# Graph matrix build and first layer joined in one program, with wide count blocks and later turning

**Trace summary.** One profiled execution on the slowest core, in us unless ns is written; L12 is line 12 of the kernel. 1 busy time (PEld: TensorE's weight loads), 2 busy tenths in 40 slices (PEclk: granted clock), 3 DMA queues, 4 the chain that ended last, 5 costly groups with the idle time before them and its releaser, 6 DMA issues. The chain is left out here.

```text
span 1047.1 us, 13884 instructions
## 1 busy us (share of the span) xinstructions
PE 809.2 (77%) x4042; PEld 603.9 (58%) x4043; DVE 625.0 (60%) x1192; ACT 249.9 (24%) x430; POOL 206.2 (20%) x147
## 2 busy tenths in 40 slices
PE   0777678781479999999987248997899949989296
PEld 0333333330357777676755137886677739989174
DVE  2878898881333476775673523223688876656853
ACT  0233333331002121212112233422200013225510
POOL 1025434510322022222120210000134320030000
PEclk9989999995589898989995668998899979999699
DMA  3555555423400000000000043002200001000023
GB/s 115 149 128 131 114 118 121 106 56 81 133 0 1 1 0 0 0 0 1 1 0 1 10 136 139 1 0 70 71 0 0 0 0 48 14 1 1 0 78 118
DMA packets 26325, 50.84 MB, mean 49 GB/s; under 512 B 9017, under 2 KB 15391, under 8 KB 26291
## 3 DMA queue, kind: packets, MB, share of 16 engines
q1 hardware_dynamic: 23691, 42.09, 15.4%
q10 hardware_dynamic: 2600, 8.32, 2.3%
HBM read 23.09 MB, written 8.33 MB: 30 GB/s over the span
## 5 line engine op out<-in xcount | busy, mean ns | idle before, releaser
L355 PE MATMUL B<-right,left 125*128 125x512 bf16 (+2 forms) x639 | 142.5, 361 | 43.8 <-DVE right L290 32.6
L290 DVE TENSOR_SCALAR right<-iota_h,record 125x1250 bf16<-125x1250 f16 (+1 forms) x213 | 120.7, 567 | 0.0
L355 PEld LDWEIGHTS B<-right,left 125*128 125x128 bf16 (+1 forms) x639 | 56.7, 101 | 105.8 <-issue 58.1
L284 DVE SCALAR_TENSOR_TENSOR left<-iota_h,record 125x128 bf16 (+3 forms) x213 | 77.3, 363 | 30.0 <-PE B L355 28.7
L1056 PE MATMUL A<-CTf,high 125*128 125x512 f32 (+1 forms) x240 | 62.1, 369 | 37.3 <-DVE low L1183 27.1
L215 POOL TENSOR_TENSOR parts<-parts 128x1024 f32<-128x1024 f32 x8 | 53.3, 6657 | 114.5 <-DMA parts<-block_out 114.5
L1305 PE MATMUL Z<-W1h,agh 128*125 128x512 f32 x160 | 64.9, 406 | 11.5 <-DVE W1l L1388 6.7
L419 ACT ACTIVATE block_out<-B 128x1250 f32<-128x1250 f32 x40 | 48.5, 1212 | 98.3 <-PE B L379 98.3
L1833 PE MATMUL H<-qT_high,guT_high 128*128 128x250 f32 (+1 forms) x240 | 69.0, 287 | 1.6 <-DVE qT_low L1503 1.6
L629 PE MATMUL Y<-WT_high,xT_high 128*125 128x512 f32 x160 | 67.7, 423 | 1.4 <-DVE xT_low L887 1.4
L1056 PEld LDWEIGHTS A<-CTf,high 125*128 125x128 f32 x240 | 41.4, 200 | 46.0 <-DVE low L1183 27.9
(11 more groups left out here) (233 smaller groups left out, 1622.7 us busy)
## 6 DMA issues: line engine op xcount, KB each, us to landing
parts<-block_out SPq DMA_DIRECT2D x96, 128.0 KB, 2.6
counts<-block_out SPq DMA_DIRECT2D x40, 156.2 KB, 2.4
X<-in_x ACTq DMA_DIRECT2D x10, 500.0 KB
out<-X SPq DMA_DIRECT2D x10, 500.0 KB
ct_dram<-ct_stage ACTq DMA_DIRECT2D x10, 312.5 KB
w1raw<-in_L_gnn_W SPq DMA_DIRECT2D x6, 512.0 KB, 3.6
CT<-ct_dram SPq DMA_DIRECT2D x2, 1250.0 KB
CT<-in_L_ffn_w_gate SPq DMA_DIRECT2D x1, 1536.0 KB, 6.6
```

What stands on the lines that cost most here:

```text
L284: dve.scalar_tensor_tensor(left[:, slot, :].rearrange("p a (k d) -> p (a k) d", k=4), iota_h[:, bass.ds(WIN * b, WIN)].unsqueeze(1).broadc ...
L290: return dve.tensor_scalar(right[:, slot, :].rearrange("p a d -> p (a d)"), iota_h[:, 0:N], record[:, bass.ds(t, 1), 1:2].rearrange("p a k ...
L355: ins = pe.matmul(out[:, at:at + size], lhs, right[:, slot, at:at + size].rearrange("p a d -> p (a d)"), start=start, stop=stop)
```

**Old kernel.**

| what | from the page or the trace of before |
|---|---|
| busy share of the span | PE 77%, VectorE 60%, ScalarE 24%, GpSimd 20% |
| granted TensorE clock, mean | 0.895 |
| first work on the edges (VectorE) | 19.77 us |
| two edge groups on TensorE (6 matmuls of up to 512 columns) | 1.22 us |
| TensorE turning of one chunk of counts, the last | 2.54 us |
| issue of the first layer's loads, SP queue | 252.32 to 272.48 us |
| first pair on VectorE: statistics, normalising, remainders | 2.47, 1.53, 4 x 0.68 us |
| starts of the first layer's first products | 0.43 us apart, from 284.9 us on 0.23 |

**Computes.**

```python
W = zeros((1024, 1024)).at[dst, src].add(edge_weight)   # from the edge list
x = x + layernorm(x) @ W.T + bias                       # first graph layer
x = x + moe_ffn(layernorm(x))                           # sigmoid encoder, router, 8 experts, decoder
# graph convolution: A[d, s] = edges s->d, plus one self loop each; deg = row sums of A
x = x + relu(dinv * (A @ (dinv * (layernorm(x) @ W1))) + b1)
x = x + quantised_ffn(layernorm(x))
```

**Patch.** The two programs become one, without the barrier between them. Rows 0 to 1023 stay 32 narrow blocks; rows 1024 to 1249 become two wide blocks of up to 128 rows that hold counts alone, copied straight to the tile that is turned. A chunk of counts is turned after four further blocks. The host passes the edge lists laid out by partition as well as `dst` in order, and the table of group ranges comes from them on VectorE and TensorE. The first pair's normalisation stands among the last blocks; the last two turnings stand between the first layer's first products. The first layer's weight loads wait for the last weight split, for their SBUF was used by the build; the degrees are read back behind them. `out` is stored by halves of 512 columns. Only the core of the diff is shown; what is not shown is moved unchanged or renamed.

```diff
+            sp.dma_start(rows[:, :, :], dst_rows.rearrange("(h q k) -> q h k", h=2, k=P)).then_inc(rows_landed, 16)
+            sp.dma_start(cols[:, 0], dst).then_inc(edges_in, 16)
+            sp.dma_start(cols[:, 1], src).then_inc(edges_in, 16)
...
+            sp.wait_ge(block_copied, BANDS + 2)
+            sp.dma_start(deg_dram[0:WIN * NARROW].rearrange("(b p) -> p b", p=WIN), degrees[0:WIN, 0:NARROW],
+                         allow_slow_non_contiguous=True).then_inc(deg_out, 16)
+            sp.dma_start(deg_dram[WIN * NARROW:BLOCKS * WIN].rearrange("(b p) -> p b", p=128), degrees[:, NARROW:BANDS],
+                         allow_slow_non_contiguous=True).then_inc(deg_out, 16)
+            sp.wait_ge(w_split, WCH + 2)
             loads = []
...
+            load(lnbr[:, :], row(ln_b, D), sem=shift_in)
...
+            sp.wait_ge(deg_out, 32)
+            sp.dma_start(deg[:, :], deg_dram[0:N].rearrange("(t p) -> p t", p=P),
+                         allow_slow_non_contiguous=True).then_inc(deg_in, 16)
+            sp.wait_ge(deg_in, 16)
...
+            with pool.Fori(0, WCH // 2 - 1) as g:
+                for par in range(2):
+                    sum_parts(g, par)
+            sum_parts(WCH // 2 - 1, 0)
+            inverse_root(0, 1).then_inc(rstd_ready[0], 1)
+            sum_parts(WCH // 2 - 1, 1)
+            pool.wait_ge(w_split, WCH + 2)
+            pool.wait_ge(block_copied, BANDS + 2)
+            pool.memset(spare[:, 0:1], 0.0).then_inc(consts, 1)
+            pool.iota(iota8i[:, :], [[1, EX]], base=0, channel_multiplier=0).then_inc(consts, 1)
+            pool.wait_ge(consts, 2)
...
+            def prologue():
+                first_norm(0, 1)
+                first_norm(1, 1)
+                pool.wait_ge(deg_in, 16)
+                pool.tensor_tensor(dinv[:, :], deg[:, :], mhalf[:, :], ALU.pow)
+                first_norm(0, 2)
...
+            link(dve.memset(iota_h[:, 0:1], 0.0))
+            size = 1
+            while size < BLOCKS * WIN:
+                more = min(size, BLOCKS * WIN - size)
+                link(dve.tensor_scalar(iota_h[:, size:size + more], iota_h[:, 0:more], float(size), None, ALU.add))
+                size += more
...
+            dve.wait_ge(rows_landed, 16)
+            dve.tensor_reduce(ends[:, 0:2], rows[:, :, :], AX.X, ALU.min)
+            dve.tensor_reduce(ends[:, 2:4], rows[:, :, :], AX.X, ALU.max).then_inc(ends_ready, 1)
+            dve.wait_ge(edges_in, 48)
+            for k in range(2):
+                dve.tensor_copy(record[:, :, k], cols[:, k]).then_inc(cols_ready, 1)
...
+            dve.wait_ge(ends_turned, 1)
+            link(dve.tensor_scalar(touch[:, 0], TP[0][0:BANDS, 0:ET], place[0:BANDS, 2:3], None, ALU.is_lt))
+            link(dve.scalar_tensor_tensor(touch[:, 1], TP[0][0:BANDS, ET:2 * ET], place[0:BANDS, 1:2], touch[:, 0],
+                                          ALU.is_ge, ALU.mult))
+            dve.tensor_tensor(marks[:, 0], touch[:, 1], iota_h[0:BANDS, 1:ET + 1], ALU.mult)
+            link(dve.tensor_tensor(marks[:, 1], touch[:, 1], descent[:, :], ALU.mult))
+            link(dve.tensor_reduce(most[:, :], marks[:, :, :], AX.X, ALU.max))
+            link(dve.tensor_scalar(span[:, 2:3], most[:, 1:2], float(ENDS + 1), -1.0, ALU.max, ALU.mult))
+            dve.tensor_scalar(span[:, 0:1], span[:, 2:3], float(ET), None, ALU.add)
+            dve.scalar_tensor_tensor(span[:, 1:2], span[:, 2:3], float(ET + ENDS + 1), most[:, 0:1], ALU.add, ALU.max
+                                     ).then_inc(span_ready, 1)
+            link(dve.tensor_copy(coef[:, :, 2], rest[:, 0]))
+            link(dve.tensor_tensor(rest[:, 1], rest[:, 0], coef[:, :, 2], ALU.subtract))
...
+            dve.wait_ge(span_turned, 1)
+            dve.tensor_copy(table[:, :, :].rearrange("a b k -> a k b"),
+                            TP[1][0:1, 0:2 * BANDS].rearrange("a (k b) -> a k b", k=2)).then_inc(table_ready, 1)
...
+            def wide_one_hots(b, slot, t):
+                first = WIN * NARROW + 128 * (b - NARROW)
+                dve.tensor_scalar(left[:, slot, :].rearrange("p a d -> p (a d)"), iota_h[0:P, first:first + 128],
+                                  record[:, bass.ds(t, 1), 0:1].rearrange("p a k -> p (a k)"), None, ALU.is_equal)
+                return dve.tensor_scalar(right[:, slot, :].rearrange("p a d -> p (a d)"), iota_h[0:P, 0:N],
+                                         record[:, bass.ds(t, 1), 1:2].rearrange("p a k -> p (a k)"), None,
+                                         ALU.is_equal)
...
+            def remainder_xn1(p, banks=range(4)):
...
+            first_step = Steps(dve, steps_first, 0)
+            for b in range(4):
+                one_hots_of(b)
+            with dve.Fori(0, WCH // 2 - 1) as g:
+                for par in range(2):
+                    for k in range(4):
+                        one_hots_of(8 * g + 4 * par + 4 + k)
+                    low_weights(g, par)
+            one_hots_of(NARROW - 4)
+            one_hots_of(NARROW - 3)
+            dve.wait_ge(x_in, 16 * TILES)
+            norm(first_step, 0, 1, lambda s: tile_of(X, s))
+            one_hots_of(NARROW - 2)
+            applied(0, 1)
+            one_hots_of(NARROW - 1)
+            low_weights(WCH // 2 - 1, 0)
+            one_hots_of(NARROW, wide_one_hots)
+            remainder_xn1(0, (0, 1))
+            one_hots_of(NARROW + 1, wide_one_hots)
+            remainder_xn1(0, (2, 3))
+            low_weights(WCH // 2 - 1, 1)
+            dve.wait_ge(consts, 2)
+            dve.tensor_copy(iota8[:, :], iota8i[:, :]).then_inc(consts, 1)
+            dve.wait_ge(consts, 3)
+            def prologue():
+                step = first_step
+                normalise(step, 1, 1)
+                for part in range(3):
+                    add_gnn(0, part)
+                dve.wait_ge(deg_in, 16)
+                dve.tensor_reduce(deg_most[:, :], deg[:, :], AX.X, ALU.max).then_inc(deg_found, 1)
+                add_gnn(0, 3)
+                added(0)
+                normalise(step, 0, 2)
+                dve.wait_ge(deg_turned, 1)
+                dve.tensor_reduce(most_parts[:, :], F[0][0:1, 0:P], AX.X, ALU.max).then_inc(f_done[0], 1)
+                dve.wait_ge(f_done[0], 1)
+                step(dve.tensor_scalar(most_parts[:, :], most_parts[:, :], 0.5 + float(COUNT_PART), None, ALU.is_gt))
+                step(dve.tensor_scalar(most_parts[:, :], most_parts[:, :], 1.0, None, ALU.add))
+                dve.tensor_copy(passes[:, :], most_parts[:, :])
+                evacuate_xn2(0)
+                remainder_xn1(1)
...
+            for c in range(4):
+                ins = pe.transpose(TP[0][0:BANDS, c * EH:c * EH + EH], ends[:, c:c + 1].broadcast_to([EH, BANDS]),
+                                   ident[0:EH, 0:EH])
+            ins.then_inc(ends_turned, 1)
+            pe.wait_ge(span_ready, 1)
+            for k in range(2):
+                ins = pe.transpose(TP[1][0:1, k * BANDS:k * BANDS + BANDS], span[:, k:k + 1],
+                                   ident[0:BANDS, 0:BANDS])
+            ins.then_inc(span_turned, 1)
...
+                if isinstance(b, int) and b >= NARROW:
+                    first = WIN * NARROW + 128 * (b - NARROW)
+                    width = min(128, N - first)
+                    pe.matmul(out[:, first:first + width], eye[:, :], eye[:, 0:width], start=False, stop=False)
+                else:
+                    pe.matmul(out[:, bass.ds(WIN * b, WIN)], eye[0:WIN, :], eye[0:WIN, 0:WIN], start=False, stop=False)
...
+            def turn_counts(g, par, there=None):
+                if there is None:
+                    for q in range(4):
+                        wait_at(pe, moved[par][q], 64 * g + 64)
+                else:
+                    pe.wait_ge(block_copied, there)
+                for k in range(3):
+                    pe.wait_ge(evacuated, 6 * g + 3 * par + k + 1)
+                    for j in range(4 * k, min(4 * k + 4, TILES)):
+                        ins = pe.transpose(TP[(k + par) % 2][0:P, 128 * (j % 4):128 * (j % 4) + 128],
+                                           counts[:, par, P * j:P * j + P], ident[:, :])
+                    ins.then_inc(turned, 1)
...
+            for k in range(4):
+                build(k, k % 2)
+            with pe.Fori(0, WCH // 2 - 1) as g:
+                for par in range(2):
+                    for k in range(4):
+                        build(8 * g + 4 * par + 4 + k, k % 2)
+                    turn_counts(g, par)
+            for k in range(NARROW - 4, NARROW):
+                build(k, k % 2)
+            last = WCH // 2 - 1
+            turn_counts(last, 0)
+            pe.wait_ge(evacuated, 3 * (WCH - 1) + 2)
+            turn(0, 1, (0, 1))
+            build(NARROW, 0)
+            pe.wait_ge(tr_free[0], 2)
+            turn_counts(last, 1)
+            pe.wait_ge(evacuated, 3 * WCH + 2)
+            turn(0, 1, (2, 3))
+            build(NARROW + 1, 1)
```

(232 more changed lines are left out.)

777 lines of the change are left out of this document (245 added, 532 removed).

**Effect.** The kernel now needs 0.75% more time.

The changed kernel takes 1060.49 us (median; 1058.02 to 1065.02) against 1051.78; the ratio is 1.0075, with a 95% interval of 1.0046 to 1.0103.

A forecast was written before the change was run, and what follows sets the result against it. VectorE was taken to set the pace of the build, with nothing useful overlapping behind it. Savings of 40, 7, 3, 3, 2, 2 and 1 (58 us), less costs of 7, 5 and 2, gave net 44: 1008 us, range 992 to 1024.

The forecast's parts named there:

- the later turning: In the build, turning chunks of counts later was to save about 2 us.
- their pace of 0.72 us: In the build, VectorE's edge groups, each a left and a right one-hot, come about 0.72 us apart.
- fewer groups: In the build, two wide blocks replace eight narrow ones: about 10 groups fewer at 0.72 us, saving 7 us.
- faster wide groups: In the wide blocks, the plain left operand lets groups run at TensorE's 0.61 us instead of 0.72: saves 3 us.
- the first pair's work moved in: In VectorE's build stage, the first pair's normalisation, application and remainders, with small steps, were to cost 7 us.
- The late loads and the degrees behind them: After the last split, weight loads start only then and the degrees come back behind them: priced at 2 us.
- the gap: From last one-hot to the first layer's first product, 44.7 us was to shrink to about 5: saves 40.
- The start: At the start of the build, the earlier edge lists were to save about 3 us.
- the halved stores: At the end of the kernel, the halved last store was to save 1 us.
- The rival named: Behind the last one-hot, last chunk's weight sums (some 18 us) and 20 us load issue in series: about 1058; slower had 0.03.

The follow-up runs named there:

- the early rounding alone: Changed kernel with ScalarE rounding a weight chunk behind the second of the next four block copies, not behind the fourth and the turning: 1040.28 us, ratio 0.9852.

**Why the prediction was wrong.**

The forecast was 1008 us, a gain of 44; the kernel took 1060.49 us, 8.7 more than before.

- **The main cause is the place of the weight split.** ScalarE rounds each chunk of weight sums to a high part, and VectorE splits off the low part. The change turns each chunk of counts two blocks later than before, and on ScalarE the rounding of that chunk's weights stands behind the turning. VectorE's split, which needs the rounded part, stayed directly behind the one-hots of four blocks. So VectorE came to it about 6.4 us too early, six times: 38.2 us of waits where before there were none. Five of the six end as soon as ScalarE has emptied the turned counts and rounded; in the first the weight sum came last, by 1.1 us. With the split two blocks later on VectorE (and the degrees read on ScalarE's queue) the waits were 0, and the kernel took 1008.11 us; with the degrees alone moved it took 1050.35. The ratios to before were 0.9576 and 0.9948: some 40 us hang on those two blocks. Against the changed kernel the narrow blocks took 169.9 us instead of 212.4, and the two wide ones 40.7 instead of 40.6.
- **The step that failed** was to book the later turning as a gain of 2 us, and to let the narrow groups keep their pace of 0.72 us. It priced the turning and not the rounding that stands behind it in ScalarE's program order. The build took 253.0 us from first to last one-hot instead of 203.2; about 198 had been implied (203.2 less 12 for fewer groups, faster wide groups and the later turning, with 7 for the first pair's work moved in).
- **A wait of VectorE can cost more than its length.** Late rounding of four chunks, put into the kernel before alone, made 15.6 us of waits and 40 us of time (1053.47 to 1093.9 us). Of this 35.5 us lie ahead of the first product: the waits, 14.9 us of longer one-hots, and 5.1 us more of VectorE waiting for TensorE. In the changed kernel TensorE starts behind such a wait at a granted clock of 0.50 (six matmuls in 2.24 us; 1.22 at 1.00), and VectorE soon waits for it in turn. In that short pause a GpSimd add gets in and holds VectorE's next operation (1.85 us for a one-hot of 0.34). With late rounding alone four adds got in between two one-hots without any pause of VectorE (2.3 to 2.7 us each), and each of them and the add behind it held a one-hot to 2.4 to 2.7 us; why there, and not in the kernel before, is not shown. The Trainium skill, "SBUF — State Buffer", section "Who interferes with whom", says of VectorE in its two-port modes: "Whoever issues first gets the shared pair for the whole instruction". That the one-hots run in such a mode no trace shows, but what they do agrees with it in both directions: a held one-hot ends 0.1 to 0.4 us behind the add, and an add that meets streaming one-hots waits for a pause. All 29 weight adds of the build that took over 5 us, in the traces of both kernels and the six runs, end 2.2 us after VectorE's next pause begins, and an undisturbed add takes 2.34.
- **The late loads and the degrees behind them were priced at 2 us.** From the first product to the first encoder product it took 58.5 us instead of 36.6, and VectorE waited 25.4 us of it for the degrees. With their read on ScalarE's queue the kernel took 1050.35 us instead of 1060.49, a gain of about 10. There the read was issued 17.4 us sooner, and landed 13.9 us behind its issue instead of 15.6; ahead of all loads, in the kernel before, it took 3.0. So the gain came from the earlier issue: among the loads the read took about 14 us on either queue (with the early rounding alone, 13.9 us on the first one). Of the rest, VectorE still waited 8.4 us for the degrees, and TensorE then 2.4 us for the last load: the encoder started at 310.8 us. The issue of the loads, 20 us long before, takes 29.5 us in the changed kernel (270.62 to 300.08).
- **Right was the gap** behind the last one-hot: 44.7 us became 2.4 (about 5 forecast). The start gained 17.3 us where 3 were forecast; the halved stores saved about 4.6 where 1 was (from the end of the last add on VectorE to the end of the span 9.2 us before, 4.6 after).
- **The wide blocks were priced too low.** 32 groups from 226.34 to 266.9 us are 1.27 us each, turnings and remainders included; 0.61 was forecast for the groups alone. Where they run undisturbed they follow in about 1.04 us: VectorE waits for a free buffer, then TensorE for the next right one-hot. With three buffers instead of two the trace shows 4.3 us less of these waits; the gain in time isn't clear of the measurement.
- **The rival named,** sums of the last chunk and all loads in series behind the last one-hot, came to nearly the right time (1058) by a wrong way: the first product followed the last one-hot by 2.4 us, and the loss lay in the middle of the build. It also counted 6.7 us for each of a chunk's two adds; that is the first one's time beside streaming one-hots, and the second took 2.3 to 2.5 us.
- **That the run with the later split equals the forecast of 1008 us is partly luck:** the start gave 14 us more than forecast, and the build still took 210.6 us where about 198 were implied; the two nearly cancel. The wide blocks, unchanged in that run, took 40.7 us where 32 groups at 0.61 make 19.5, with some of the first pair's work among them.

**What to carry over.**

When work is moved later on one engine, list what stands behind it in that engine's program order and who waits for that; a consumer on the busiest engine has to move by as much. A wait on the busiest engine can cost more than its length, if TensorE's clock falls in it and another engine gets the shared ports. An add on GpSimd that gets through only in a pause of VectorE should not be what VectorE itself will stop for. A small read that someone waits for should be issued ahead of bulk loads; issued among them it took some 14 us here on either queue.

**What was not expected of the hardware.**

- In the kernel after, TensorE's granted clock fell with its idle time in the build. Stretches of both kernels (from and to, length in us, then busy time of TensorE, weight loads, VectorE, ScalarE, GpSimd, granted clock as a share of 2.4 GHz, DMA share, GB/s), before and then after:

```profile
90.00:120.00 30.00, 22.21 (x121) 10.54 (x120) 28.55 (x69) 10.13 (x16) 11.24 (x3) 1.00 0.53 121
120.00:150.00 30.00, 20.96 (x118) 10.82 (x116) 24.43 (x57) 10.53 (x18) 17.88 (x4) 1.00 0.58 129
```

```profile
90.00:120.00 30.00, 20.15 (x86) 9.18 (x84) 22.10 (x47) 7.62 (x12) 5.37 (x3) 0.72 0.48 119
120.00:150.00 30.00, 17.78 (x81) 8.16 (x81) 21.83 (x44) 8.92 (x14) 6.55 (x3) 0.83 0.45 102
```

A level of 1.00 is 2.4 GHz, and 0.50 is 1.2; 0.72 is a mean over a stretch with both. With the split two blocks later it was 0.90 and 0.88 in the same stretches. Over the six stretches from 30 to 210 us the mean is 0.95 before, 0.80 after and 0.92 with the later split, so most of the fall came with the waits.

- The same GpSimd add of 128 x 1024 takes from 2.34 to 13.72 us; the longest ones are those of the run with the split two blocks later, in which VectorE never waits for the weights. What makes an add long is the wait for VectorE's next pause.
- The edge lists could be worked on at 6.62 us (before: 19.77). Before, the loads of x were issued at the start as well and the lists had another layout; which of the two delayed them was not separated.
